# Embedding products of both bands of a pair, one in each row half of TensorE

### Which function is being tuned?

```python
t = x.reshape(b, C0, H * W).transpose(0, 2, 1)      # x: normalised over the last axis, C0 = 64
h = t @ w_embed                                     # 64 -> 128 channels
...                                                 # attention in two branches gives x1, x2
att = jnp.concatenate([x1, x2], axis=2) @ w_proj + b_proj
h = h + att
m = _ln(h, g2, b2)
m = gelu(m @ w_fc1 + b_fc1) @ w_fc2 + b_fc2
h = h + m
y = h @ w_out                                       # 128 -> 64 channels, then added to the input
```

### What does the change do?

For the even band of a pair, two matmuls are issued, one for each band, each over 64 rows (`tile_position` names the row half) and each into a bank of its own; bank 7 is the second. The odd band's own embedding product goes away; only its product with `wpr` is left, which adds to the bank filled a step earlier. VectorE reads the bank of the band.

```diff
-        CH, CT1, CT2, CF, CY = bank[0], bank[1], bank[2], bank[3:5], bank[5:7]
+        CH, CT1, CT2, CF, CY = [bank[0], bank[7]], bank[1], bank[2], bank[3:5], bank[5:7]
...
                         pe.wait_ge(c_hs, n + 1)
-                        pe.matmul(CH, wemb[:, A.k % 2, :], c_xn[:, A.k // 2, :], start=True, stop=False)
-                        pe.matmul(CH, wpr[:, :], att[:, bass.ds(A.i * WT, WT)], start=False, stop=True).then_inc(c_h, 1)
+                        if A.k % 2 == 0:
+                            for w in range(2):
+                                at = slice(C0 * w, C0 * w + C0)
+                                pe.matmul(CH[w], wemb[at, w, :], c_xn[at, A.k // 2, :], start=True, stop=False,
+                                          tile_position=(C0 * w, 0), skip_group_check=True)
+                        pe.matmul(CH[A.k % 2], wpr[:, :], att[:, bass.ds(A.i * WT, WT)], start=False, stop=True,
+                                  skip_group_check=True).then_inc(c_h, 1)
...
-                        dve.tensor_scalar(c_hT[:, A.k % 4, :], CH, BP, None, ALU.add).then_inc(c_hs, 1)
+                        dve.tensor_scalar(c_hT[:, A.k % 4, :], CH[A.k % 2], BP, None, ALU.add).then_inc(c_hs, 1)
```

### What did one profiled run look like?

One profiled execution on the slowest core, in us unless ns is written; L12 is line 12 of the kernel. 1 busy time (PEld: TensorE's weight loads), 2 busy tenths in 40 slices (PEclk: granted clock), 3 DMA queues, 4 the chain that ended last, 5 costly groups with the idle time before them and its releaser, 6 DMA issues. The chain is left out here.

```text
span 6202.2 us, 104638 instructions
## 1 busy us (share of the span) xinstructions
PE 5643.7 (91%) x28078; PEld 1982.7 (32%) x28078; DVE 4382.2 (71%) x9473; ACT 3749.7 (60%) x8085; POOL 3693.0 (60%) x6554
## 2 busy tenths in 40 slices
PE   4999998986999998967999998959999989898988
PEld 3222222432222223442222223432222224344443
DVE  6777886556777885567778874467778865476776
ACT  4777776335777774355777773357777753355554
POOL 5777775126777773147777771157777741266666
PEclk6999999987999999978999999969999999888998
DMA  2111111121111111121111111121111111111111
GB/s 67 40 39 39 39 39 39 46 57 43 39 39 39 39 39 41 46 62 37 39 39 39 39 35 46 39 64 39 39 39 39 39 36 47 42 41 41 45 44 31
DMA packets 330193, 262.25 MB, mean 42 GB/s; under 512 B 89744, under 2 KB 288208, under 8 KB 329680
## 3 DMA queue, kind: packets, MB, share of 16 engines
q1 hardware_dynamic: 329680, 256.35, 18.0%
HBM read 69.39 MB, written 50.33 MB: 19 GB/s over the span
## 5 line engine op out<-in xcount | busy, mean ns | idle before, releaser
L1007 DVE TENSOR_REDUCE mx<-ps 128x2 f32<-128x1024 f32 x2048 | 2414.2, 1221 | 736.9 <-PE ps L570 731.4
L835 ACT ACTIVATE work<-ps 128x512 f32<-128x512 f32 x4096 | 2227.6, 599 | 722.0 <-PE ps L582 688.5
L582 PE MATMUL ps<-work 98*128 98x512 f16 (+1 forms) x4096 | 1346.6, 385 | 32.3 <-ACT work L835 7.9
L1306 POOL TENSOR_TENSOR cv_acc<-cv_acc,cv_tmp 128x192 f32<-128x192 f32 (+1 forms) x1792 | 1126.6, 629 | 0.0
L592 PE MATMUL ps<-work,vaug 128*20 128x512 f32 x8192 | 1080.6, 599 | 36.4 <-ACT work L835 3.8
L1300 POOL TENSOR_SCALAR cv_tmp<-vT,cw 128x192 f32<-128x192 f32 (+1 forms) x2048 | 893.2, 439 | 323.2 <-POOL cv_acc L1306 323.2
L877 ACT ACTIVATE work<-ps,cols 128x512 f32<-128x512 f32 x512 | 351.8, 687 | 757.3 <-PE ps L688 753.7
L570 PE MATMUL ps<-work 64*128 64x512 f16 x4096 | 633.8, 388 | 116.2 <-DMA work<-parts 79.5
L582 PEld LDWEIGHTS ps<-work 98*128 98x128 f16 (+1 forms) x4096 | 335.3, 97 | 1182.8 <-ACT work L835 737.2
L1212 POOL TENSOR_TENSOR lnr<-mv,konst 128x4 f32<-128x4 f32 (+1 forms) x224 | 45.4, 203 | 1061.2 <-DVE mv L959 1061.2
L748 PE MATMUL ps<-work,att 128*128 128x512 f32 x1024 | 541.4, 672 | 7.4 <-DVE imgT L1177 7.4
(11 more groups left out here) (130 smaller groups left out, 6892.2 us busy)
## 6 DMA issues: line engine op xcount, KB each, us to landing
work<-parts SPq DMA_DIRECT2D x4096, 32.0 KB, 2.0
work<-in_x SPq DMA_DIRECT2D x128, 128.0 KB, 2.8
xn_scratch<-work SPq DMA_DIRECT2D x128, 128.0 KB, 2.4
imgT<-xn_scratch SPq DMA_DIRECT2D x128, 128.0 KB, 2.7
imgT<-in_x SPq DMA_DIRECT2D x128, 128.0 KB, 2.7
x_scratch<-imgT SPq DMA_DIRECT2D x128, 128.0 KB, 2.3
att<-x_scratch SPq DMA_DIRECT2D x32, 512.0 KB, 4.3
out<-work SPq DMA_DIRECT2D x32, 512.0 KB, 3.2
```

Source lines behind the costliest of these rows:

```text
L582: pe.matmul(ST[u % 2], kcat[0:depth_of(j), t.T.q, head(j), P * i:P * i + P], qcat[0:depth_of(j), t.T.q, head(j), :], start=True, stop=True ...
L835: act.activation(probs[:, u % 8, :], ST[u % 2], ACT.Exp).then_inc(s_exp, 1)
L1007: dve.tensor_reduce(mx[:, t.M.q % 2, :, 0, 2 * g + p], SM[p], AX.X, ALU.max, negate=True) \
L1306: pool.tensor_tensor(acc[cut], acc[cut], tmp[(n - 1) % 2][cut], ALU.add).then_inc(s_cvc, 1)
```

### What were the times without the change?

| | before |
|---|---|
| time, median of 3 runs (lowest to highest) | 6199.36 us (6198.18 to 6200.91) |
| the profiled execution's own time, and its span | 6204.01 us, 6202.2 us |
| TensorE matmul busy | 5643.7 us (91%) |
| VectorE, ScalarE, GpSimd busy | 71%, 60%, 60% |
| embedding products of this stage (line 712) | 256 instructions, median 595 ns |

### What was predicted before the run?

TensorE sets the even band's pace, the VectorE and GpSimd chain the odd band's turn. About nothing gained there, 6 to 13 us added for the form switch, a few microseconds back at image starts: 6206 us, range 6190 to 6222 us.

### Faster or slower?

The kernel needs nearly the same time, 0.18% more.

| | before | after |
|---|---|---|
| time, median of 20 runs (lowest to highest) | 6199.75 us (6179.91 to 6212.57) | 6206.40 us (6201.25 to 6220.24) |
| ratio, after to before | | 1.0018, 95% interval 1.0010 to 1.0026 |
| the profiled execution's own time, and its span | 6204.01 us, 6202.2 us | 6206.84 us, 6205.0 us |
| TensorE matmul busy | 5643.7 us (91%) | 5609.4 us (90%) |

The account below looks back on a forecast made before the run.

Parts of the forecast that it names:

- without the odd product TensorE arrives sooner and waits longer, the gain is about nothing: Odd band: without its 0.86 us embedding product TensorE waits 0.86 us longer for the bias addition; gain about nothing.
- the two row halves run side by side: Even band: half-array products overlap, as sixteen half-array instructions took 2.08 us where eight full ones took 1.94 us.
- the way to a slower end that the prediction named: Even band: a lone row pair does not overlap and grows by 0.86 us, 55 us in all, to 6254 us.
- a change of form costs 0.1 to 0.2 us per pair: Even band, where TensorE sets the pace: the new array-form switch costs this 64 times, 6 to 13 us.
- a few microseconds come back at the start of each image: Projection stage, start of each image: a gain of a few microseconds, set against the cost of the form switch.
- The outcome given the highest chance, a change within 0.2%: Whole kernel: time within 0.2% of before, chance 0.55; faster by over 0.2% had 0.17, slower 0.28.

### Why was the prediction right, and where a term was off?

**The outcome.** The forecast was 6206 us, within 6190 to 6222 us. The changed kernel took 6206.40 us against 6199.75 us, and 6212.80 us against 6192.97 us when measured again. The main cause: the product that was taken from TensorE lay where TensorE then waits for a chain of VectorE and GpSimd, so that nothing came back (that stretch took 6.10 us before and 6.09 us after), and the row-halved products that replace it change the array's form in the band where TensorE sets the pace. A pair of bands grew from 16.82 to 17.01 us, 64 times 0.19 = 12 us.

**The step "without the odd product TensorE arrives sooner and waits longer, the gain is about nothing" held.** The odd band's turn needs the bias addition, which follows the normalisation on VectorE, which waits for GpSimd. From the even to the odd turn the stretch was 6.10 us before and 6.09 us after. With the odd band's product simply left out of the kernel before, the pair stayed at 16.82 us and the time at 1.0004 of before. With GpSimd's power step (1.01 us) replaced by a short multiplication, the pair of the kernel before fell by 0.13 us and that of the changed one by 0.49 us: the spare time was there and the chain held it. One size was off: TensorE started the first layer of the odd band only 0.57 us sooner after the even turn (3.74 us instead of 4.31) and not 0.86, because that layer then waits 0.29 us for VectorE's input of the MLP. It changes nothing in the outcome, but it is a part of what a shorter chain cannot win back.

**The step "the two row halves run side by side" held.** Made in full form, one after the other in the even band, the two products gave a pair of 17.68 us and 6241.66 us, 0.67 us per pair more than the row halves. So the way to a slower end that the prediction named, a pair that does not overlap at 6254 us, did not come about.

**The step "a change of form costs 0.1 to 0.2 us per pair" held, at its upper end.** It was 0.19 us, 12 us in all, of an estimate of 6 to 13 us. It comes neither with the second product nor with the second bank: with only the even band's own product in one row half, one bank and nothing moved, the pair was 17.01 us too. The row-halved products take 1.06 us to the next start where the full one in their place took 0.96, and the full product with `wpr` behind them 0.96 to 0.97 us where it took 0.86; the weights of that product are loaded together with its first matmul instead of 0.42 us before it. The Trainium skill says in "TensorEngine Tiling (Array Packing)", section Key Properties, that changing the tiling mode, unlike changing the tile, drains the engine. This trace fits that, with 0.10 us more for the products on each side of the new boundary; the drain itself is no row of it.

**The term that was wrong: "a few microseconds come back at the start of each image".** No row stood behind it, and time was lost there instead. The last output of the fourth image came 16.7 us later in the trace of the changed kernel, and only 12 us of that are the 0.19 us of 64 pairs; the rest, 4 to 5 us, was lost ahead of the first outputs of the four images. With the odd band's product left out and nothing put in its place, the last output was 2.9 us later with the pair unchanged: taking the product away gave nothing back there. The cause of the loss stays open. At the first image's start the granted clock was 0.50 and then 0.72 in two stretches of 6 us, where it had been 0.62 and 0.95 before; the last column but two of each row:

```profile
1066.00:1072.00 6.00, 4.30 (x9) 1.72 (x10) 0.75 (x1) 0.00 (x0) 0.00 (x0) 0.62 0.69 206
1072.00:1078.00 6.00, 2.21 (x8) 0.90 (x7) 3.29 (x13) 0.00 (x0) 1.63 (x4) 0.95 0.19 56
```

```profile
1066.00:1072.00 6.00, 4.08 (x6) 1.03 (x6) 0.75 (x1) 0.00 (x0) 0.00 (x0) 0.50 0.70 205
1072.00:1078.00 6.00, 2.82 (x6) 1.25 (x6) 2.71 (x13) 0.00 (x0) 1.63 (x4) 0.72 0.20 63
```

Busy times in these rows are, in order, of TensorE, its weight loads, VectorE, ScalarE and GpSimd; first the kernel before, then after. A clock of 0.50 is the lower of the two levels, 1.2 GHz, all through, and what lies between mixes it with 2.4 GHz. TensorE had waited 6.3 us for the first load in either kernel. It would be wrong to read the later clock as the result of the odd band's missing product. In the second trace of the changed kernel the same two stretches show 0.68 and 0.89 (and the next 6 us 0.55, against 0.77 in the kernel before), and the way from the first bias addition to the first output was no shorter, 28.2 us against 27.6 in the first trace and 27.1 before. With only the even band's product in a row half, and the odd one in its place as before, they show 0.50 and 0.59.

**The total came out near 6206 us partly by luck.** The sum added 6 to 7 us to the kernel before. The last output, which is free of the experts' phase behind it, came 16.7 us later, and 15.4 us later when the changed kernel was measured again: over twice what the sum added. The medians differ by 6.65 us in the first measurement and by 19.8 us in the second. The experts' phase, the same code in all kernels, took 762.0 to 788.5 us in eight traces, a scatter of four times the difference that was forecast; in the first pair of traces it took back 13.7 of the 16.7 us. How much of such scatter is left in the medians is not known. The outcome given the highest chance, a change within 0.2%, came true in the first measurement (ratio 1.0018) and not in the second (1.0027).

### What carries over to other kernels?

An instruction taken from the busiest engine is worth what the next wait behind it leaves: where the engine then stands at a semaphore for a chain of other engines, look whether that chain starts from the thing removed. If not, the gain is at most the time by which the engine came later than the chain; here it was already 0.08 us early, and 0.86 us less work gained nothing. At a place where the engine sets the pace the same 0.86 us cost their full price: the second product, made in full form in the even band, took the pair from 16.82 to 17.68 us. Packing two small products into halves of the array pays only at such a place, and going into and out of the form has a price per visit: here 0.19 us against the 0.86 us of a second product, 0.67 us to the good against two full products one after the other. Whether a longer run of halved products spreads that price was not measured in this stage. And where a phase elsewhere scatters more than the effect, read the effect from the stage itself (a period, or the time of its last output) and not from the total.

### What did the runs show of the hardware that was not expected?

The experts' phase, with the same code, took between 762.0 and 788.5 us in eight traces, and the granted clock goes with it. Over the whole phase, with 1902 matmul instructions in each trace, it was 0.88 where the phase took 787.2 and 788.5 us, 0.89 at 785.4, 0.90 at 773.5, 0.91 at 762.7 to 765.9 and 0.92 at 762.0. The first window of 200 us in that phase, of the kernel before and of the kernel before with the shorter chain (phases of 787.2 and 762.7 us):

```profile
5400.00:5600.00 200.00, 182.59 (x481) 85.54 (x480) 141.79 (x541) 105.77 (x344) 122.62 (x182) 0.85 0.14 40
```

```profile
5400.00:5600.00 200.00, 177.09 (x509) 82.02 (x507) 152.82 (x578) 113.88 (x371) 136.45 (x202) 0.93 0.16 45
```

The clock was 0.85 in the one and 0.93 in the other, both mixes of the two levels, while TensorE moved through the same loop with about 90% busy time (91% and 89%). What decides which level is granted in a given execution stays open.
